# Attention and experts kernel: one score matmul of the second key tile moved ahead of the wait for the lone unit

## The diff under test

Unit (hh 0, c 0) of the second tile, bank 5, is scored next to the lone pair, ahead of the sums and of the wait for `lone_taken`. Only unit (hh 1, c 0), bank 4, stays behind that wait. The units, banks and counts of the semaphores stay the same.

```diff
             def score_lone(g):
                 u, s = divmod(g, STEPS)
                 score(u, 1, 1, 2 * s + 1, 4).then_inc(lone_scored, 1)
-                score(u, 0, 1, 2 * s + 1, 6).then_inc(b_scored, 1)
+                for c in (1, 0):
+                    score(u, 0, c, 2 * s + 1, 5 + c).then_inc(b_scored, 1)
 
             def score_b(g):
                 u, s = divmod(g, STEPS)
-                score(u, 0, 0, 2 * s + 1, 5).then_inc(b_scored, 1)
                 score(u, 1, 0, 2 * s + 1, 4).then_inc(b_scored, 1)
```

## The computation

```python
# x: (1, 1024, 128), ctx_1024: (1, 6404, 128), masked keys at the end
q = split_heads(layernorm(x) @ Wq.T + bq)          # 16 heads of 8
k = split_heads(layernorm(ctx) @ Wk.T + bk)
v = split_heads(layernorm(ctx) @ Wv.T + bv)
logits = einsum('bhqd,bhkd->bhqk', q * 8 ** -0.5, k)
logits = where(mask, -inf, logits)
attn = softmax(logits)                              # exponentials: 16 x 1024 x 6404
out = einsum('bhqk,bhkd->bhqd', attn, v)
x = x + out.reshape(1, 1024, 128) @ Wo.T + bo
x = x + experts(layernorm(x))
```

## Where the time went without the edit

| | before |
|---|---|
| median of 3 runs | 919.61 us (917.08 to 924.34) |
| profiled execution | 920.65 us, its span 918.9 us |
| PE busy | 810.3 us (88%) |
| DVE busy | 781.7 us (85%) |
| ACT busy | 713.6 us (78%) |
| mean granted TensorE clock | 0.964 |
| L585, 200 times | 1875 ns each |
| L590, 200 times | 1452 ns each, 33.7 us idle before them |
| L1065, all score matmuls, 1600 | 388 ns each |
| L1095, all sums, 3200 instructions | 598 ns each |

### One profiled run, no edit

One profiled execution on the slowest core, in us unless ns is written; L12 is line 12 of the kernel. 1 busy time (PEld: TensorE's weight loads), 2 busy tenths in 40 slices (PEclk: granted clock), 3 DMA queues, 4 the chain that ended last, 5 costly groups with the idle time before them and its releaser, 6 DMA issues.

```text
span 918.9 us, 13929 instructions
## 1 busy us (share of the span) xinstructions
PE 810.3 (88%) x5549; PEld 207.4 (23%) x5549; DVE 781.7 (85%) x1590; ACT 713.6 (78%) x524; POOL 35.8 (4%) x59
## 2 busy tenths in 40 slices
PE   2781499999999999999999999999999999869998
PEld 1450111111111111111111111111111111145665
DVE  4992189999999999999999999999999999975444
ACT  1361289999999999999999999998999899812221
POOL 3470000000000000000000000000000000000000
PEclk9996579999999999999999999999999999988999
DMA  9564300010001000100010010001000001000100
GB/s 184 117 146 136 107 35 1 1 35 23 1 2 49 9 1 1 58 1 1 18 42 1 2 35 24 1 1 54 5 1 1 5 1 42 1 0 13 34 23 23
DMA packets 23276, 28.43 MB, mean 31 GB/s; under 512 B 4767, under 2 KB 18819, under 8 KB 22415
## 3 DMA queue, kind: packets, MB, share of 16 engines
q1 hardware_dynamic: 16495, 24.18, 9.1%
q10 hardware_dynamic: 6720, 3.41, 2.2%
HBM read 19.95 MB, written 6.90 MB: 29 GB/s over the span
## 4 chain that ended last, share of the span: by engine, by line
DVE 36%; PE 29%; ACT 28%; DMA 2%; issue 2%; SPq 2%; ACTq 2%; DVEq 0%
DVE ctx_in L813 15%; ACT probs L590 14%; ACT probs L585 11%; PE banks L1095 9%; PE banks L1065 7%; DVE ctx_in L796 6%; DVE probs L818 4%; PE banks L1210 3%; PE banks L1202 3%; PE banks L1204 3%; DVE ctx_in L802 2%; DVE ctx_in L807 2%; DMA kparts_dram<-probs 2%; ACT probs L578 2%; ACTq L517 2%
## 5 line engine op out<-in xcount | busy, mean ns | idle before, releaser
L1095 PE MATMUL banks<-probs,v_all 128*9 128x512 f32 x3200 | 419.3, 598 | 4.2 <-DVE ctx_in L842 2.4
L585 ACT ACTIVATE probs<-banks 128x2048 f32<-128x2048 f32 x200 | 374.9, 1875 | 0.0
L813 DVE SCALAR_TENSOR_TENSOR ctx_in<-ctx_in 128x512 f32<-128x512 f32 x501 | 343.1, 685 | 4.6
L590 ACT ACTIVATE probs<-banks 128x1536 f32<-128x1536 f32 x200 | 290.4, 1452 | 33.7 <-PE banks L1065 26.1
L1065 PE MATMUL banks<-qaug,kaug 52*128 52x512 bf16 x1600 | 274.7, 388 | 40.0 <-ACT probs L590 12.1
L796 DVE TENSOR_SCALAR ctx_in<-banks 128x512 int32<-128x512 f32 x167 | 114.6, 686 | 60.8 <-PE banks L1065 60.5
L1065 PEld LDWEIGHTS banks<-qaug,kaug 52*128 52x128 bf16 x1600 | 61.6, 94 | 444.9 <-ACT probs L590 184.9
L818 DVE SCALAR_TENSOR_TENSOR probs<-ctx_in 128x512 f32<-128x512 f32 x167 | 113.8, 682 | 0.0
L1095 PEld LDWEIGHTS banks<-probs,v_all 128*9 128x9 f32 x3200 | 48.6, 88 | 139.8 <-issue 122.1
L802 DVE TENSOR_SCALAR ctx_in<-ctx_in 128x512 int32<-128x512 int32 x167 | 69.9, 419 | 0.0
L807 DVE TENSOR_SCALAR ctx_in<-ctx_in 128x512 int32<-128x512 int32 x167 | 69.7, 418 | 0.0
(11 more groups left out here) (138 smaller groups left out, 303.3 us busy)
## 6 DMA issues: line engine op xcount, KB each, us to landing
kparts_dram<-probs SPq DMA_DIRECT2D x12, 384.0 KB, 8.2
kaug<-kparts_dram SPq DMA_DIRECT2D x14, 300.2 KB
ctx_in<-ctx ACTq DMA_DIRECT2D x4, 832.0 KB, 19.4
kaug<-kparts_dram SPq DMA_DIRECT2D x14, 200.1 KB
nT<-w_up SPq DMA_DIRECT2D x8, 256.0 KB, 2.7
qaug<-qparts_dram SPq DMA_DIRECT2D x12, 128.0 KB
kaug<-kparts_dram SPq DMA_DIRECT2D x14, 100.1 KB
wdown<-w_down SPq DMA_DIRECT2D x1, 1024.0 KB, 8.6
```

What stands on the lines that cost most here:

```text
L585: nc.scalar.activation(probs_a[g % 4].rearrange("p (b n) -> p b n", n=BANK), banks[:, 0:4, :], ACT.Exp, scale=EXP_SCALE).then_inc(a_done, 1)
L590: nc.scalar.activation(probs_b[g % 4][:, 0:3 * BANK].rearrange("p (b n) -> p b n", n=BANK), banks[:, 4:7, :], ACT.Exp, scale=EXP_SCALE).th ...
L813: nc.vector.scalar_tensor_tensor(poly[k % 2], frac[k % 2] if first else poly[k % 2], EXP_D[d], frac[k % 2], ALU.add, ALU.mult).then_inc(vc ...
L1095: return nc.tensor.matmul(banks[32 * unit:32 * unit + VW, 7, :], v_all[:, tile, 2 * u + unit // QC, :], unit_probs, start=first, stop=Fals ...
```

## Timing with the edit

Run time went up by 2.0%.

| | before | after |
|---|---|---|
| median | 920.09 us (915.13 to 924.34, 6 runs) | 938.13 us (934.82 to 942.2, 6 runs) |
| ratio | 1 | 1.0196 (95% interval 1.0152 to 1.024) |
| span of the profiled execution | 918.9 us | 936.1 us |
| first to last large exponential (L585) | 109.9 to 797.4: 687.5 us | 109.0 to 815.6: 706.6 us |
| PE busy | 810.3 us | 831.3 us |

What follows compares the result with a forecast made beforehand. The prediction took the loop from small exponential through lone pair, sums and last pair as the bound. 0.89 us per six steps, 33 times, is 29.5 us, less about 2: 27.5 us more, forecast 947 us, 932 to 954.

Steps and rivals of the forecast that it cites:

- What closes the step: Main loop: small exponential, lone pair, sums, last pair, small exponential form the closed loop of a 3.28 us step, not L796.
- Own slot for the moved matmul: Ahead of the sums: the moved matmul shares its head's rows with the one before, so takes its own 0.215 us slot.
- The score left behind takes as long alone as the pair did: Last score behind the sums: the one matmul left there was to take as long as the pair, 0.39 us.
- Position, not number: TensorE in a step: the 0.44 us after the last score's start hides extra work only behind the sums and last score.
- The size of the term: Main loop: 1.07 us less some 0.18 us gives 0.89 us lost per six steps; 27.5 us more in all.
- steps without sums: Main loop steps that have no sums: about 2 us taken off the 29.5 us loss.
- The way to the other side: Wait before the last scores: L796 really releases them, later sums fit into it, time stays 919 us; within 1% 0.12.

## Review

### Why the prediction was right in its mechanism and too high in its sum

The main cause of the slowdown, 917 to 920 us before and 938 us after: the moved matmul takes a slot of its own of 0.215 us on TensorE, and that slot now stands between the end of ScalarE's small exponential (L590) and the last score that the next small exponential needs. The first scores stood 0.32 us ahead of the sums and now stand 0.53 us ahead, and a steady step went from 3.28 to 3.44 us. With the same matmul put behind the sums but still ahead of the wait for the lone unit, where it runs beside the last score, the kernel took 918.11 us, a ratio of 1.0012 (0.9981 to 1.0043) to the kernel before.

**What closes the step: right in four steps of six.** The prediction held that the closed loop is small exponential, first scores, sums, last score, and that VectorE's L796, which the waits name as the releaser, is not what releases the last scores. With one score matmul taken out of that wait, that matmul still followed the sums by 0.98 us, and the kernel took 918.11 us. What looked like a wait of 0.86 us for L796 is, in a steady step, the time of the sums themselves. In the other two steps of six, the one with VectorE's copy and one other, VectorE did release the last scores: they began 0.06 us behind its end, and 1.09 and 1.14 us behind the sums in the mean.

**Own slot for the moved matmul: right.** The prediction said that matmuls of different heads run side by side and two of the same head do not. A redundant matmul of head 1 added ahead of the sums left the time at 939.85 us; a redundant one of head 0 made it 970.56 us (one run). In the traces four matmuls of alternating heads took 0.60 us, against 0.82 us with three of the same head. The Trainium skill, TensorEngine Tiling (Array Packing), section Key Properties, says that different tiles of the array can load weights and multiply in parallel. The traces agree, with the heads on different halves of the array's rows.

**The score left behind takes as long alone as the pair did: wrong by 0.03 us.** The small exponential starts 0.457 us behind the last slot where that slot holds a pair (the kernel before, the kernel with the moved matmul behind the sums), and 0.423 us where it holds a single score (the kernel after and the kernels with a redundant matmul). So parting the pair also gave 0.034 us back in each step. With both scores of head 0 behind the sums, where the last slot held a pair again, the steady step was 3.475 us, 0.03 us above the changed kernel's 3.445. Why a pair takes longer to release ScalarE, no run shows; its second matmul starts only 0.003 us behind the first.

**Position, not number: right.** The prediction had TensorE's extra work hidden behind the last score and paid for ahead of it. A redundant matmul ahead of the sums cost 32 us; the same one among the first tile's scores, behind the last score, gave 939.5 us in all. With both of head 0 behind the sums and only the lone unit ahead, the kernel took 940.96 us: the slot costs on either side of the sums, and the pushed-back sums are not the harm in themselves.

**The size of the term: too high.** The prediction took 27.5 us, and the loop lost 19.1 us. Its 0.89 us in six steps was 0.215 us in each of five, less 0.18 us for steps in which VectorE was late already; measured are 0.57 us. Three things were mis-sized:

- A clean step lost 0.165 us, not 0.215. Of the missing 0.05 us, 0.034 is the pair that became a single score. The rest, some 0.015 us, is a near tie: before, TensorE often came to the first scores straight from the sums ahead of them (its weight loads idled 0.86 us, the mere length of the sums, where they idle 1.02 us now), and the first scores started 0.218 us behind the large exponential in the mean, where they now start 0.204 us behind it. The redundant slot ahead of the sums met neither, as the last score was single already, and cost 0.215 us: 3.44 to 3.66 us.
- Two steps in six had been made late by VectorE and lost only 0.045 and 0.03 us. They hid 0.12 and 0.135 us, 0.26 us together, not 0.18: the prediction counted the steps with the copy and left out the other one, though the waits for L796 were above 0.86 us too (134.1 / 151 = 0.89 us, or 4 us in all).
- About 2 us were taken off for steps without sums, where the last score would come early anyway. Those steps did become 0.10 us shorter, but the step behind each grew by 0.26 us (means over seven pairs of heads), so nothing was saved there.

5 x 0.165 - 0.26 = 0.57 us in six steps, 33.3 times, is 19 us, and that is the loop's loss.

**The way to the other side** was that L796 really releases the last scores and the later sums fit into that wait. In the kernel after L796 ended 0.4 us before the last score began, and the score freed from that wait came no earlier in a steady step. What there was of such waits is the 0.26 us in six steps above.

### What to carry to other kernels

In this kernel every slot that stood in the closed loop between two engines lengthened it, and a matmul that had run free beside a partner on the other half of the array cost a full slot once it stood behind another of its own half ahead of the sums. So before moving an instruction out of a wait, look whether it was covered there and what it will stand in front of. A wait as long as the work ahead of it takes to stream may be no wait, whatever releaser is named: see how long before the wait's end the named instruction had finished (0.19 and 0.40 us here where it was not the releaser, 0.06 us where it was). An added delay is first swallowed by steps that were late for another reason; count all of those places one by one before multiplying.

### What the runs showed of the hardware beyond that

The loop's first steps can run near half clock. The granted clock of 15 us stretches around the loop's start, before:

```profile
95.00:110.00 15.00, 6.59 (x16) 2.62 (x16) 0.00 (x0) 1.05 (x2) 0.00 (x0) 0.56 0.36 112
110.00:125.00 15.00, 12.22 (x52) 1.72 (x54) 10.34 (x19) 11.31 (x7) 0.00 (x0) 0.56 0.21 77
125.00:140.00 15.00, 14.35 (x110) 2.50 (x106) 13.83 (x29) 14.51 (x10) 0.00 (x0) 0.99 0.03 12
```

and in the kernel with the redundant matmul of head 0:

```profile
110.00:125.00 15.00, 11.36 (x77) 2.37 (x76) 12.41 (x24) 13.69 (x9) 0.00 (x0) 1.00 0.22 79
```

The columns are the stretch, its length, the busy us of PE, PEld, DVE, ACT and POOL, the granted clock, and DMA. Ahead of the loop TensorE did nothing from 80 to 95 us and little from 95 to 110 us, and the clock stood near its lower level of 1.2 GHz. Three steps of the kernel before then took 4.54 us each, two of the kernel after 4.94 us, and the kernel with the redundant matmul had none, the clock being up already. Three such steps cost some 4 us more than three at the full clock (3.28 us each). The clock also goes with the time from one execution to the next: of 13 runs of the kernel before, the fastest (913.66 us) had a mean granted clock of 0.973 and the slowest (922.73 us) one of 0.960. The kernel with the redundant matmul took 32 us more than the changed one, where its steady steps alone (3.66 against 3.44, and against 3.61 in every sixth) add up to 37. Of the missing 5 us, 3 are the two half-clock steps of the kernel after, and some 1.5 are the steps without sums, which did not grow.

TensorE pays about 0.11 us when it turns from scores to sums: three score slots one after another take 0.215 us each, but from the last of them to the sums it is 0.32 us. The Trainium skill, TensorEngine Tiling (Array Packing), section Key Properties, has it that a change of tiling mode drains the engine. The scores use two halves of the array's rows and the sums use four groups of its columns, and the traces agree with that rule in that the turn costs 0.11 us, though no run here tells the drain apart from the load of the sums' weights.
